# Weighing and summing the two expert results by products with diagonal matrices on TensorE

## The diff under test

Two diagonal 128x128 float32 matrices are made for each of the 64 tiles, by VectorE, three in each step of the expert stage from its ninth tile on: the identity times one column of weights. In the combine stage TensorE multiplies each by the loaded result, both into the same PSUM range, and VectorE adds the residual from there. ScalarE's weighing, GpSimd's addition and VectorE's multiply-add are gone. SyncE loads three groups ahead in place of two, and a slot of the load's ring is free again once TensorE has read it. Tiles in SBUF move: the combine stage's rings lie over those of the expert stage, and the diagonals take 64 KB of each partition in four pieces (DT = 16 tiles, two matrices each).

```diff
+        diag = [sb("diag0", [P, DT, 2, P], F32), sb("diag1", [P, DT, 2, P], F32)]
+        diag.append(sb("diag2", [P, DT, 2, P], F32, starts["rope_cos"]))
+        diag.append(sb("diag3", [P, DT, 2, P], F32, starts["p1"]))
...
 SyncE, combine:
-                    if b := at(2):
-                        wait(sp, z_made, (b.idx - CRING + 1) * GT)
+                    if b := at(3):
+                        wait(sp, psz_ready, b.idx - CRING + 1)
                         sp.dma_start(y01[:, b.slot]...)
...
 GpSimd, combine:
-                    if b := at(1):
-                        pool.wait_ge(weighed, b.idx * GT + GT)
-                        g.tensor_tensor(z[:, b.slot], z[:, b.slot], x1_all[:, bass.ds(b.idx * GT, GT), 0:C],
-                                        ALU.add).then_inc(summed, 1)
...
 ScalarE, combine:
-                    if b := at(1):
-                        act.wait_ge(comb_in[b.slot], b.turn * 16 + 16)
-                        wait(act, zo_made, (b.idx - CRING + 1) * GT)
-                        for k in range(GT):
-                            a.activation(z[:, b.slot, k], y01[:, b.slot, k, 0], ACT.Copy,
-                                         scale=top_w[:, 0, bass.ds(b.idx * GT + k, 1)]).then_inc(weighed, 1)
...
 VectorE, experts:
+                        for n in range(3 * (b.idx - 8), min(3 * (b.idx - 7), 2 * NT)):
+                            if n >= 0:
+                                v.tensor_scalar(diag[n // (2 * DT)][:, n // 2 % DT, n % 2], ident[:, :],
+                                                top_w[:, n % 2, n // 2:n // 2 + 1], None, ALU.mult).then_inc(diag_made, 1)
...
 VectorE, combine:
-                    dve.wait_ge(summed, b.idx + 1)
-                    for k in range(GT):
-                        v.scalar_tensor_tensor(out=z[:, b.slot, k], in0=y01[:, b.slot, k, 1],
-                                               scalar=top_w[:, 1, bass.ds(b.idx * GT + k, 1)], in1=z[:, b.slot, k],
-                                               op0=ALU.mult, op1=ALU.add).then_inc(z_made, 1)
+                    dve.wait_ge(psz_ready, b.idx + 1)
+                    wait(dve, zo_made, (b.idx - CRING + 1) * GT)
+                    v.tensor_tensor(z[:, b.slot], ps_h[:, b.idx // 2 % 2, b.par].rearrange("p (k c) -> p k c", k=GT),
+                                    x1_all[:, b.idx * GT:b.idx * GT + GT, 0:C], ALU.add).then_inc(z_made, 1)
...
 TensorE, combine:
+                pe.wait_ge(diag_made, 2 * NT)
+                pe.wait_ge(gelu_done, NR * HC)
+                def step(at):
+                    if b := at(0):
+                        pe.wait_ge(comb_in[b.slot], b.turn * 16 + 16)
+                        wait(pe, z_made, b.idx - 3)
+                        for k in range(GT):
+                            n = b.idx * GT + k
+                            for m in range(2):
+                                ins = t.matmul(ps_h[:, b.idx // 2 % 2, b.par, k * C:(k + 1) * C], diag[n // DT][:, n % DT, m],
+                                               y01[:, b.slot, k, m], start=(m == 0), stop=(m == 1))
+                        ins.then_inc(psz_ready, 1)
```

More of the change, by code:

```diff
@@ L142, in sb @@
             tile = ctx.enter_context(nc.sbuf_tensor(name, shape, dt))
-            starts[name] = (nc.sbuf_base - (int(np.prod(shape[1:])) * BYTES[dt] + 31) // 32 * 32)
+            starts[name] = (nc.sbuf_base - int(np.prod(shape[1:])) * BYTES[dt]) // 32 * 32
             return tile
@@ L1136, in _ @@
                 run_all(NB, step, -3, 4, RING)
-        return dict(starts=starts, w1_split=w1_split, w1_raw=w1_raw, w2_sb=w2_sb, b2_sb=b2_sb, ident16=ident16,
+        return dict(starts=starts, w1_split=w1_split, w1_raw=w1_raw, w2_sb=w2_sb, b2_sb=b2_sb, ident16=ident16, ident=ident,
                     placed=placed, scattered=scattered, w1_in=w1_in, w2_in=w2_in, biases_in=biases_in, w1_hi=w1_hi,
@@ L1158, in ring_sems @@
             return [sem(f"{name}{i}") for i in range(n)]
-        starts, w1_split, w2_sb, b2_sb, ident16 = (attn[k] for k in ("starts", "w1_split", "w2_sb", "b2_sb", "ident16"))
+        starts, w1_split, w2_sb, b2_sb, ident16, ident = (attn[k] for k in ("starts", "w1_split", "w2_sb", "b2_sb", "ident16", "ident"))
         placed, scattered, w1_lo, w2_in, biases_in, filling_made = (
@@ L1179, in experts @@
         assert sb.end <= starts["below"]
-        xs = sb("xs", [P, XRING, RB, ROWLEN], F32, starts["k_stack"] + 16384)
+        first_free = starts["k_stack"] + 16384
+        xs = sb("xs", [P, XRING, RB, ROWLEN], F32, first_free)
         xs_split = sb("xs_split", [P, 2, 2, RB, C], F16)
@@ L1186, in experts @@
         ys = sb("ys", [P, XRING, RB, C], F32)
-        y01 = sb("y01", [P, CRING, GT, 2, C], F32)
+        diag_start = sb.end
+        DT = NT // 4
+        diag = [sb("diag0", [P, DT, 2, P], F32), sb("diag1", [P, DT, 2, P], F32)]
+        assert sb.end <= starts["row_f"]
+        diag.append(sb("diag2", [P, DT, 2, P], F32, starts["rope_cos"]))
+        diag.append(sb("diag3", [P, DT, 2, P], F32, starts["p1"]))
+        assert sb.end <= starts["w_qkv"] + 3040
+        y01 = sb("y01", [P, CRING, GT, 2, C], F32, first_free)
         z = sb("z", [P, CRING, GT, C], F32)
         zo = sb("zo", [P, CRING, GT, C], F32)
-        assert sb.end <= starts["row_f"]
-        zst = sb("zst", [P, CRING, GT, 6], F32, starts["p1"])
+        assert sb.end <= diag_start
+        zst = sb("zst", [P, CRING, GT, 6], F32, starts["rope_cos"] + 16384)
         zmv = sb("zmv", [P, CRING, GT, 2], F32)
@@ L1195, in experts @@
         zb = sb("zb", [P, CRING, GT], F32)
-        top_w = sb("top_w", [P, 2, NT], F32)
+        top_w = sb("top_w", [P, 2, NT], F32, starts["x_in"])
+        assert sb.end <= starts["x_in"] + 8192
         ps_t = psum("ps_t", [P, 512], F32)
@@ L1220, in experts @@
         comb_in = ring_sems("comb_in", CRING)
-        weighed = sem("weighed")
-        summed = sem("summed")
+        diag_made = sem("diag_made")
+        psz_ready = sem("psz_ready")
         z_made = sem("z_made")
@@ L1275, in step @@
                         sp.dma_start(tiles_at(out_rows, b.idx * GT, GT), zo[:, b.slot]).then_inc(stored[b.slot], 16)
-                run_all(NGRP, step, -2, 2, CRING)
+                run_all(NGRP, step, -2, 3, CRING)
                 for s in range(CRING):
@@ L1443, in combine @@
                 def combine(b):
-                    dve.wait_ge(summed, b.idx + 1)
-                    for k in range(GT):
-                        v.scalar_tensor_tensor(out=z[:, b.slot, k], in0=y01[:, b.slot, k, 1],
-                                               scalar=top_w[:, 1, bass.ds(b.idx * GT + k, 1)], in1=z[:, b.slot, k],
-                                               op0=ALU.mult, op1=ALU.add).then_inc(z_made, 1)
-                    dve.wait_ge(z_made, b.idx * GT + GT)
+                    dve.wait_ge(psz_ready, b.idx + 1)
+                    wait(dve, zo_made, (b.idx - CRING + 1) * GT)
+                    v.tensor_tensor(z[:, b.slot], ps_h[:, b.idx // 2 % 2, b.par].rearrange("p (k c) -> p k c", k=GT),
+                                    x1_all[:, b.idx * GT:b.idx * GT + GT, 0:C], ALU.add).then_inc(z_made, 1)
+                    dve.wait_ge(z_made, b.idx + 1)
                     for k in range(GT):
@@ L1522, in _ @@
                 run_all(NR, step, -1, 3, XRING)
+                pe.wait_ge(diag_made, 2 * NT)
[10 more added lines that the diff above has]
+                        ins.then_inc(psz_ready, 1)
+                run_all(NGRP, step, -2, 2, CRING)
 class Kept:
```

## The program it belongs to

```python
top_w, top_i = jax.lax.top_k(probs, TOP_K)                    # TOP_K = 2
top_w = top_w / (top_w.sum(axis=-1, keepdims=True) + 1e-09)
...
sel = jnp.take_along_axis(out_all, top_i[:, :, None], axis=1)
out = (sel * top_w[:, :, None]).sum(axis=1)
...
x = _layernorm(x + _L0_ffn_ref(x, ...), axis=-1)
```

## Where the time went without the edit

| what | us |
| --- | --- |
| median of three runs (lowest, highest) | 1074.99 (1072.34, 1076.27) |
| the profiled execution, its own time | 1077.21 |
| its span in the trace | 1075.4 |
| last of TensorE's work | about 1002 |
| first group's load issued, landed | 1008.14, 1012.05 |
| GpSimd adds the residual, first group and last | 1013.41, 1065.51 |
| VectorE's multiply-add of the last group begins | 1066.81 |
| VectorE, 128x512 float32 addition or product with one operand in PSUM (L765) | 0.678 |
| group load of 512 KB, median from issue to landing | 4.1 |
| VectorE busy from 1012 to 1076 | 44.0 |
| GpSimd busy from 1012 to 1076 | 40.2 |
| TensorE busy from 950 to 1000, VectorE, GpSimd of 20 us at 940 | about all; 5.1; 15.8 |

### Its profile

One profiled execution on the slowest core, in us unless ns is written; L12 is line 12 of the kernel. 1 busy time (PEld: TensorE's weight loads), 2 busy tenths in 40 slices (PEclk: granted clock), 3 DMA queues, 4 the chain that ended last, 5 costly groups with the idle time before them and its releaser, 6 DMA issues.

```text
span 1075.4 us, 27655 instructions
## 1 busy us (share of the span) xinstructions
PE 843.5 (78%) x8966; PEld 679.0 (63%) x9061; DVE 792.4 (74%) x2040; ACT 652.4 (61%) x1587; POOL 698.3 (65%) x773
## 2 busy tenths in 40 slices
PE   2577888888888888888888898885699999999200
PEld 1345666666666666666666676653599999999200
DVE  5588899999999999999999999956222222222385
ACT  1336556665666656565656665544577777777377
POOL 5655366667666766676667666526377777778575
PEclk9679999999999999999999999987699999999655
DMA  2547455545554554455445544534423233321365
GB/s 57 116 91 150 80 114 127 115 93 121 127 111 93 125 126 105 101 127 126 96 106 126 122 95 111 132 111 141 106 78 85 82 81 81 84 78 54 120 201 170
DMA packets 143100, 117.39 MB, mean 109 GB/s; under 512 B 15104, under 2 KB 136208, under 8 KB 142960
## 3 DMA queue, kind: packets, MB, share of 16 engines
q1 hardware_dynamic: 132144, 95.00, 39.0%
q0 software_dynamic: 8640, 17.97, 5.7%
q10 hardware_dynamic: 2176, 2.64, 0.8%
HBM read 28.03 MB, written 24.31 MB: 49 GB/s over the span
## 4 chain that ended last, share of the span: by engine, by line
DVE 39%; PE 29%; issue 13%; POOL 9%; SPq 4%; DMA 3%; ACT 2%; DVEq 0%; ACTq 0%; POOLq 0%
PE ps_y L1509 12%; DVE row_max L729 10%; DVE rope_sin L765 4%; DVE row_max L732 4%; DVE parts L773 4%; POOL rope_sum L451 3%; DVE pick L826 3%; PE ps_h L1498 3%; PE ps_h L1497 3%; PE ps_h L1496 3%; DVE rope_cos L765 3%; SPq L347 2%; DMA q_stack<-parts 2%; POOL rstd L481 2%; PE ps_t L1483 2%
## 5 line engine op out<-in xcount | busy, mean ns | idle before, releaser
L586 ACT ACTIVATE p<-ps_exp 128x512 f32<-128x512 f32 x384 | 230.1, 601 | 247.0 <-PE ps_exp L1052 192.3
L451 POOL TENSOR_TENSOR rope_sum<-rope_cos,rope_sin 128x512 f32<-128x512 f32 x128 | 162.3, 1268 | 80.6 <-DVE rope_sin L765 75.7
L729 DVE TENSOR_REDUCE row_max<-ps_max 128x2 f32<-128x512 f32 x256 | 173.3, 679 | 22.7 <-PE ps_max L1029 22.7
L1436 DVE SCALAR_TENSOR_TENSOR dest<-xs,expert_no 128x2 int32<-128x2 f32 x71 | 34.8, 490 | 184.3 <-PE ps_y L1509 184.3
L1292 POOL DMA_INDIRECT y_dram<-ys,dest x142 | 137.7, 970 | 50.5 <-issue 44.3
L489 POOL DMA_INDIRECT xs_dram<-x_all,row_no x128 | 135.4, 1058 | 34.5 <-issue 31.3
L1027 PE MATMUL ps_max<-k_stack,q_stack 120*128 120x256 f16 x512 | 102.0, 281 | 47.6 <-DVE row_max L732 32.2
L1509 PE MATMUL ps_y<-w_sb,hid 128*128 x1136 | 138.4, 275 | 0.0
L1509 PEld LDWEIGHTS ps_y<-w_sb,hid 128*128 128x128 f32 x1136 | 132.3, 192 | 1.1 <-issue 0.3
L1339 ACT ACTIVATE hid<-ps_h,b_sb 128x256 f32<-128x256 f32 x284 | 111.3, 475 | 13.6 <-PE ps_h L1498 13.5
L458 POOL TENSOR_TENSOR parts<-rope_sum,parts 128x512 f16<-128x512 f32 x64 | 74.3, 1160 | 45.3 <-ACT parts L528 44.3
(11 more groups left out here) (186 smaller groups left out, 2012.9 us busy)
## 6 DMA issues: line engine op xcount, KB each, us to landing
k_stack<-parts SPq DMA_DIRECT2D x192, 128.0 KB
q_stack<-parts SPq DMA_DIRECT2D x192, 128.0 KB
xs<-xs_dram SPq DMA_DIRECT2D x71, 132.0 KB, 2.3
y<-y_dram SPq DMA_DIRECT2D x16, 512.0 KB, 4.1
k_stack<-parts SPq DMA_DIRECT2D x96, 64.0 KB
q_stack<-parts SPq DMA_DIRECT2D x96, 64.0 KB
x_in<-x SPq DMA_DIRECT2D x32, 128.0 KB, 3.7
out<-zo SPq DMA_DIRECT2D x16, 256.0 KB, 2.4
```

What stands on the lines that cost most here:

```text
L451: g.tensor_tensor(rope_sum[:, s], rope_cos[:, s], rope_sin[:, s], ALU.add if s else ALU.subtract).then_inc(sum_done, 1)
L586: a.activation(dst, ps_exp[:, u % 2], ACT.Exp, scale=SCALE).then_inc(exp_done, 1)
L729: v.tensor_reduce(row_max[:, b.par, 1, h:h + 2], ps_max[:, u % 2].rearrange("p (h t) -> p h t", h=2), AX.X, ALU.max).then_inc(max_done, 1)
```

## Forecast, written ahead of the run

A loop of load, weighing and normalizing bounded the combine stage; afterwards VectorE would. First load at 1012.05, products 3.6, VectorE from 1015.7, 15 groups at 2.65 to 1055.4, slow groups to 1057, plus 8.1: 1065; predicted 1065.5 us, range 1059 to 1075.

## Timing with the edit

Change in run time: -1.4%.

| what | before | after |
| --- | --- | --- |
| median of four runs each, us | 1074.01 | 1059.31 |
| span of the profiled execution | 1075.4 | 1059.1 |
| attention, to the experts' first transpose on TensorE | 762.44 | 761.76 |
| from there to the issue of the combine stage's first load | 245.70 | 245.58 |
| from that issue (1008.14 / 1007.34) to the end | 67.26 | 51.76 |

The ratio is 0.9858, with a 95% interval of 0.9835 to 0.988: 14.7 us by the medians. The traces differ by 16.3, and 15.5 of that lies behind the issue of the combine stage's first load. The 128 diagonals took 42.9 us of VectorE in the experts' stage, and that stage did not get longer (245.58 against 245.70).

A forecast was written before the change was run, and what follows sets the result against it.

The forecast's parts named there:

- the one that was given 0.16: Whole kernel: the outcome "same", chance 0.16, beside faster 0.77 and slower 0.07.
- a loop through the loads: Combine stage before: load 4.1 us, ScalarE weighs 1.3, normalizes an older group 1.6, next load; about 7.1 for two groups.
- VectorE's pace of 2.5 to 2.6 us a group: Combine stage after: 2.75 a group, less 1.20 of multiply-add, plus 0.68 for addition, plus about 0.3 of semaphore gaps.
- the sum: Combine stage: VectorE begins at 1015.7, 15 groups at 2.65 to 1055.4, slow groups to about 1057, then 8.1: 1065.
- the slow groups: Combine stage: some groups slower than VectorE's pace, moving the end of 15 groups from 1055.4 to about 1057.
- a first pass: Start of the combine stage: first load lands at 1012.05, products take 3.6 us, then VectorE begins at 1015.7.
- The end: Combine stage, from the last group's first VectorE work to the end: 8.6 us before, 8.1 after.
- The diagonals cost nothing: Experts' stage: making diagonals adds no time, as VectorE is busy 5.1 of 20 us there while TensorE is full.
- The strongest way to the other side: Combine stage: TensorE idles, its clock falls to or stays at 1.2 GHz, products set 3.6 us a group: 1078.

The follow-up runs named there:

- the swap: The kernel before, with ScalarE normalizing group t-2 ahead of weighing group t+1 in each step, loads still two ahead: 1075.7 us, ratio 0.9988.

## Afterwards

### Why the prediction was right in its direction and short in its size

Forecast were 1065.5 us within 1059 to 1075; measured were 1059.31, at the low edge of that range, and a gain of 14.7 us where 9.5 were forecast. A faster kernel was given a chance of 0.77, and the kernel is faster beyond its interval (0.9835 to 0.988), but by less than 2%; if faster is taken to begin at 2%, the outcome is the one that was given 0.16, and so was the forecast time itself, 0.9% below.

**What bounded the kernel before: a loop through the loads, right.** The prediction read that a load could go out only after ScalarE had normalized an older group, and that this stood behind ScalarE's weighing of a younger load, some 7 us for two groups. In the kernel before, with nothing changed but SyncE loading three groups ahead in place of two, 9.0 us of the stage went (67.26 to 58.25), and a group took 2.87 us on average in place of 3.47. ScalarE's own 1.28 and 1.63 us then filled the time.

**The main cause of the measured outcome** is this: the loop of loads and stores no longer holds the stage, and what remains in its place, VectorE at 1.97 us a group, is short. The stage fell from 67.26 to 51.76 us, 15.5 of the 16.3 us between the traces. Either half of the change opens the loop, loads ahead alone by 9.0 us, the move to TensorE alone (the changed kernel with loads two ahead) by 8.8; both together by 15.5, since with loads three ahead alone ScalarE works without a pause at 2.91 us a group, and the move takes the weighing out of that. That ScalarE and not VectorE, which was as full (11.66 of 12 us against 11.63), set this middle pace is argued from the waits and was not tried. That VectorE sets the new pace is shown by taking its statistics twice: 0.9 us more a group made the stage 8.3 us longer, at an even 2.88 us a group, with no wait left but the first. Which of the three pieces of arithmetic that left their engines matters most was not separated.

**The step that failed: VectorE's pace of 2.5 to 2.6 us a group.** It was 1.97. The prediction took VectorE's whole busy time of the old stage, 44.0 us or 2.75 a group, swapped a multiply-add of 1.20 for an addition of 0.68, and added 0.3 for semaphore gaps, which makes 2.53; the sum then used 2.65. Two of the terms were wrong. The old busy time held waiting: the 128x4 product of mean and reciprocal root had a mean of 379 ns, and once GpSimd's 128x512 addition was gone it had 131, so 0.25 us a group went that the diff does not name. The traces show the stretched ones lasting until that addition ended (with loads three ahead, 1032.87 to 1033.67, with GpSimd's addition ending at 1033.64). The Trainium skill, in the page "SBUF — State Buffer", section "SBUF: two separate sides", says that a VectorE instruction with two SBUF inputs and a GpSimd one share a pair of ports under an exclusive lock; these pairs agree with it. And there were no gaps to add: the records of VectorE overlap a little at their ends, and 2.07 us of them fit into steps of 1.97. Without the two, the prediction's own terms give 1.98. They make 0.55 us a group, 8.3 us over 15 groups, and the 2.65 of the sum in place of 2.53 makes another 1.9. Against these 10.2 us, the slow groups took 4.6 more than allowed; with a first pass 0.5 earlier than forecast this gives the 6 by which the trace's end (1059.1) came in below the forecast's 1065.

**The slow groups: undersized.** About 1.6 us were allowed for them, 6.2 us came. The first products took 3.8 us as forecast (3.6), and the clock rose after some six us of unbroken work, within the second group's products, where some five and two groups were forecast. The sum did not have that TensorE would run dry once for a load (2.3 us), that the clock would then fall again and make the next products 3.7 us in place of 2.1 (together 3.3 us of VectorE's time), and that the last five groups would wait for loads (2.0 us) while DMA moved up to 371 GB/s. The Trainium skill, in "TensorE: Matmul & The Clock Gate", section "HAM oscillation — how this bites in real kernels", tells of short bursts of products between waits for DMA losing the full clock each time; the trace agrees for this one wait of 2.3 us and not for the later, shorter ones, behind which the clock stood at 1.00. With 40 unread products that kept TensorE busy until 1.2 us before the first products, the clock did not fall while there were products and the stage took 4.0 us less, one trace against one.

**The end: right.** From the last group's first work on VectorE to the end 8.1 us were forecast and 8.2 measured.

**The diagonals cost nothing: right.** The experts' stage took 245.58 us with them and 245.70 without, though VectorE worked 42.9 us more in it. TensorE had no pause from 765 to 1000 us in either trace.

**The strongest way to the other side** was products at 1.2 GHz for the whole stage. It held for the first group, most of the second and the seventh, and no further.

### What to carry to other kernels

Where engines work through fixed lists, look for the loop that leads from a load back to a load, and divide its length by the groups it spans; a lookahead of one more group can be worth as much as moving arithmetic (9.0 us against 8.8 here). Before swapping the order of two jobs on one engine, trace the loop that the new order closes: here it was of the same length, and the swap gained nothing. When a pace is built from an engine's old busy time, take for each instruction the duration that it has with nothing beside it, for what stretched it may go with the change.

### What the runs showed of the hardware

- A VectorE product of 128x4 elements from two SBUF tensors took 131 ns on its own, and up to 0.87 us when it met GpSimd's 128x512 float32 addition; it then ended when that addition did. VectorE's multiply-adds of 128x128, also with two SBUF tensors, took 2.15 us for four when that addition ran beside them, and 1.11 to 1.16 when GpSimd's power function on 128x4 (1.04 us) ran beside most of the four.
- In the changed kernel TensorE's granted clock fell from 1.0 to 0.5 behind 2.3 us without work, 0.1 us after the products had begun again. With loads two ahead it fell 1.3 us into the products that came behind 2.9 us without work, and stayed at 1.0 behind a later wait of 1.98 us.
- A delay of 1.8 us at the start of the stage was 4.0 at its end, in one pair of traces: it put off the first store and the load behind it, and behind the wait for that load the clock fell.
